# Attention matmuls of a fused attention and expert layer issued as column tiles of 32

## What was changed

Scores, keyed products, query and key projections and value projections, which were single matmuls with 128 stationary columns, are each issued as four matmuls with 32 stationary columns at column positions 0, 32, 64 and 96, over the same moving operand and into the same bank. The transposes of the maxima and of the experts' scores become matmuls against the identity, the latter in four column tiles. The transposes of 128 x 128 that remain (of the normalised input, of the outputs and of the features) stay as they are; the two halves of the input's and of the features' transposes now stand at one place in the order, with the waits of both in front, and ScalarE's copies of the former follow a step later.

```diff
--- before.py
+++ after.py
@@ -544,8 +544,10 @@
 
         def pe_project(bank, weight, half, chunks=range(CHUNKS)):
             for c in chunks:
-                last = nc.tensor.matmul(misc[bank][:], weight[:, c, half * P:(half + 1) * P], normedT[:, c, :],
-                                        start=(c == 0), stop=(c == CHUNKS - 1))
+                for j in range(P // 32):
+                    last = nc.tensor.matmul(misc[bank][32 * j:32 * j + 32, :],
+                                            weight[:, c, half * P + 32 * j:half * P + 32 * j + 32], normedT[:, c, :],
+                                            start=(c == 0), stop=(c == CHUNKS - 1), tile_position=(0, 32 * j))
             if c == CHUNKS - 1:
                 last.then_inc(s_qk_ps, 1)
 
@@ -553,13 +555,16 @@
             for i in which:
                 t = 2 * pair + i
                 for c in range(CHUNKS):
-                    last = nc.tensor.matmul(misc[bank][:, i * DIM:(i + 1) * DIM], normedT[:, c, t * P:(t + 1) * P],
-                                            wv[:, c, :], start=(c == 0), stop=(c == CHUNKS - 1))
+                    for j in range(P // 32):
+                        last = nc.tensor.matmul(misc[bank][32 * j:32 * j + 32, i * DIM:(i + 1) * DIM],
+                                                normedT[:, c, t * P + 32 * j:t * P + 32 * j + 32], wv[:, c, :],
+                                                start=(c == 0), stop=(c == CHUNKS - 1), tile_position=(0, 32 * j))
             if i == 1:
                 last.then_inc(s_v_ps, 1)
 
         def pe_max_t(bank, k):
-            nc.tensor.transpose(misc[bank][0:UNIT_HEADS * TILES, 0:P], row_max[:, k, :], ident).then_inc(s_mT_ps, 1)
+            nc.tensor.matmul(misc[bank][0:UNIT_HEADS * TILES, 0:P], row_max[:, k, :], ident, start=True, stop=True,
+                             tile_position=(0, 0)).then_inc(s_mT_ps, 1)
 
         def pe_out_t(bank):
             for t in range(TILES):
@@ -583,7 +588,10 @@
             last.then_inc(s_sc_ps, 1)
 
         def pe_expert_scores_t(bank=misc[0]):
-            nc.tensor.transpose(bank[:, 0:P], scoreT[:, 0:P], ident).then_inc(s_scT_ps, 1)
+            for j in range(P // 32):
+                last = nc.tensor.matmul(bank[32 * j:32 * j + 32, 0:P], scoreT[:, 32 * j:32 * j + 32], ident,
+                                        start=True, stop=True, tile_position=(0, 32 * j))
+            last.then_inc(s_scT_ps, 1)
 
         def pe_score(pe, tile_no, i, par, group):
 
@@ -591,15 +599,21 @@
 
             bank, back = score_place(i)
             wait(pe, s_rowmax, tile_no - back + 1)
-            nc.tensor.matmul(score_bank[bank][:], QS[0:STACK, par, head, t * P:(t + 1) * P],
-                             KS[0:STACK, par, head, :], start=True, stop=True).then_inc(s_score, 1)
+            for j in range(P // 32):
+                last = nc.tensor.matmul(score_bank[bank][32 * j:32 * j + 32, :],
+                                        QS[0:STACK, par, head, t * P + 32 * j:t * P + 32 * j + 32],
+                                        KS[0:STACK, par, head, :], start=True, stop=True, tile_position=(0, 32 * j))
+            last.then_inc(s_score, 1)
 
         def pe_keyed(pe, tile_no, i, par, group):
 
             head, t = 4 * group + i // TILES, i % TILES
             wait(pe, s_exp, tile_no - 1)
-            nc.tensor.matmul(keyed_bank[i % 2][:], KS[0:FULL, par, head, t * P:(t + 1) * P],
-                             QS[0:FULL, par, head, :], start=True, stop=True).then_inc(s_keyed, 1)
+            for j in range(P // 32):
+                last = nc.tensor.matmul(keyed_bank[i % 2][32 * j:32 * j + 32, :],
+                                        KS[0:FULL, par, head, t * P + 32 * j:t * P + 32 * j + 32],
+                                        QS[0:FULL, par, head, :], start=True, stop=True, tile_position=(0, 32 * j))
+            last.then_inc(s_keyed, 1)
 
         def pe_values_sum(t, k, par, group, bank=value_bank):
 
@@ -678,11 +692,10 @@
                 pe_values(0, 1, (0,))
             if first and at == (0, 2):
                 pe_values(0, 1, (1,))
-            if at == (0, 0) and not last and not first:
+            if at == (0, 2) and not last and not first:
                 pe.wait_ge(s_normed, TILES * (b + 2))
                 pe.wait_ge(s_attn, 4 * b - 2)
                 pe_normed_t(0)
-            if at == (0, 2) and not last and not first:
                 pe.wait_ge(s_mrest, 4 * b + 1)
                 if b > 1:
                     pe.wait_ge(s_scores, b - 1)
@@ -784,11 +797,10 @@
                 pe_max_job(pe, b + 1, 0, 0)
             if at == (13, 0) and last:
                 pe_found(pe, 0, score_bank[1])
-            if at == (14, 0) and not first:
+            if at == (14, 1) and not first:
                 pe.wait_ge(s_feats, TILES * b)
                 pe.wait_ge(s_attn, 4 * b + 2)
                 pe_feats_t(0)
-            if at == (14, 2) and not first:
                 pe.wait_ge(s_mrest, 4 * b + (4 if last else 5))
                 pe_feats_t(1)
             if at == (15, 1) and not first:
@@ -1059,8 +1071,8 @@
             if s % 4 == 0 and c == 0 and not (first and s < 8):
                 act_out(act, 4 * b + s // 4 - 2)
             if not last:
-                if at in ((0, 1), (0, 3)) and not first:
-                    act_normed_t(act, b + 1, c // 2)
+                if at in ((0, 2), (0, 3)) and not first:
+                    act_normed_t(act, b + 1, c - 2)
                 if first and at == (1, 0):
                     act_values(act, 1, 1, 1, 0)
                 if at in PART_AT:
```

## The computation

```python
x = x + _layernorm(_L0_attn_ref(_layernorm(x), Wq, Wk, Wv))     # 16 heads of 16
x = x + _layernorm(_L0_ffn_ref(_layernorm(x), ...))             # 8 experts, hidden 1024

# attention
q, k, v = x @ Wq.T, x @ Wk.T, x @ Wv.T      # q and k then get a factor that depends on the batch
weights = softmax(q k^T / sqrt(16))          # 512 x 512 for each batch and head
out = weights @ v

# expert layer: each token goes to the expert whose centroid scores highest
expert = argmax(feats @ centroids.T)
y = feats' + relu(h @ W1[expert].T + b1) @ W2[expert].T + b2    # h: layernorm with the expert's gamma, beta
out = alpha * y + (1 - alpha) * feats        # alpha = sigmoid(feats . centroid)
```

## Where the time went without the edit

| | before |
|---|---|
| median of 3 runs | 824.1 us |
| profiled execution: time / span | 824.14 / 822.0 us |
| granted TensorE clock, mean | 0.993 |
| TensorE busy | 787.8 us (96%), 4700 matmul records |
| weight loads | 445.6 us (54%) |
| VectorE busy | 588.4 us (72%) |
| ScalarE busy | 485.7 us (59%) |
| GpSimd busy | 330.7 us (40%) |
| TensorE's share of the chain that ended last | 85% |

### Its profile

One profiled execution on the slowest core, in us unless ns is written; L12 is line 12 of the kernel. 1 busy time (PEld: TensorE's weight loads), 2 busy tenths in 40 slices (PEclk: granted clock), 3 DMA queues, 4 the chain that ended last, 5 costly groups with the idle time before them and its releaser, 6 DMA issues.

```text
span 822.0 us, 14463 instructions
## 1 busy us (share of the span) xinstructions
PE 787.8 (96%) x4700; PEld 445.6 (54%) x4700; DVE 588.4 (72%) x1404; ACT 485.7 (59%) x1102; POOL 330.7 (40%) x528
## 2 busy tenths in 40 slices
PE   8799999999999999999999998899999999999994
PEld 3433333434433433433433432389999998888893
DVE  5898888888788878878878789554687544446542
ACT  2376767867777767777777667544343433454341
POOL 3112214414514514514505303335565555557532
PEclk9999999999999999999999999999999999999998
DMA  5423122222223223224114136687666796676640
GB/s 163 122 65 92 53 79 79 99 81 79 82 88 91 78 78 105 66 79 115 54 54 127 53 129 224 242 335 230 223 225 227 276 338 233 225 238 205 241 144 4
DMA packets 62659, 117.64 MB, mean 143 GB/s; under 512 B 9775, under 2 KB 48435, under 8 KB 56051
## 3 DMA queue, kind: packets, MB, share of 16 engines
q1 hardware_dynamic: 57017, 101.76, 37.2%
q0 software_dynamic: 4992, 14.43, 5.2%
q10 hardware_dynamic: 576, 0.52, 0.2%
HBM read 78.54 MB, written 13.50 MB: 112 GB/s over the span
## 4 chain that ended last, share of the span: by engine, by line
PE 85%; DVE 6%; ACT 4%; DMA 2%; issue 1%; SPq 1%; POOL 0%; POOLq 0%; DVEq 0%; ACTq 0%
PE value_bank L608 14%; PE score_bank L594 13%; PE keyed_bank L601 11%; PE score_bank L835 8%; PE misc L845 8%; PE value_bank L845 7%; PE keyed_bank L835 7%; PE misc L547 6%; DVE row_max L1258 3%; PE misc L556 3%; ACT store L1053 2%; PE misc L566 2%; PE score_bank L825 1%; DMA wqkv_room<-pack 1%; PE misc L572 1%
## 5 line engine op out<-in xcount | busy, mean ns | idle before, releaser
L1258 DVE TENSOR_REDUCE row_max<-score_bank 128x1 f32<-128x512 f32 x512 | 335.1, 680 | 77.3 <-PE score_bank L594 74.4
L1053 ACT ACTIVATE store<-keyed_bank 128x512 f32<-128x512 f32 x512 | 292.8, 599 | 135.2 <-PE keyed_bank L601 132.2
L594 PE MATMUL score_bank<-store 96*128 96x512 bf16 x512 | 194.4, 385 | 6.0 <-DVE row_max L1258 3.3
L601 PE MATMUL keyed_bank<-store 99*128 99x512 bf16 x512 | 194.1, 382 | 5.7 <-ACT store L1053 4.4
L594 PEld LDWEIGHTS score_bank<-store 96*128 96x128 bf16 x512 | 49.4, 97 | 154.6 <-DVE row_max L1258 114.0
L608 PE MATMUL value_bank<-store,values 128*32 128x512 f32 x992 | 132.1, 605 | 0.1
L601 PEld LDWEIGHTS keyed_bank<-store 99*128 99x128 bf16 x512 | 49.5, 98 | 89.8 <-ACT store L1053 61.0
L1105 ACT ACTIVATE store<-score_bank,wqkv_room 128x128 f32<-128x128 f32 x152 | 43.6, 376 | 63.2 <-PE score_bank L835 63.2
L1710 POOL TENSOR_TENSOR parts<-rest,parts 128x512 bf16<-128x512 f32 x30 | 34.7, 1156 | 96.5 <-ACT parts L1016 95.4
L845 PE MATMUL misc<-store 128*128 x304 | 68.8, 380 | 0.0
L1105 ACT ACTIVATE store<-keyed_bank,wqkv_room 128x128 f32<-128x128 f32 x128 | 36.4, 370 | 53.3 <-PE keyed_bank L835 53.3
(11 more groups left out here) (221 smaller groups left out, 1011.9 us busy)
## 6 DMA issues: line engine op xcount, KB each, us to landing
store<-w1t SPq DMA_DIRECT2D x26, 1024.0 KB, 6.5
store<-parts SPq DMA_DIRECT2D x188, 128.0 KB, 2.4
values<-w1t SPq DMA_DIRECT2D x13, 1024.0 KB, 5.3
store<-w2t SPq DMA_DIRECT2D x12, 1024.0 KB, 8.1
rows_dram<-rows SPq DMA_DIRECT2D x8, 1024.0 KB, 4.5
wqkv_room<-pack SPq DMA_DIRECT2D x39, 134.0 KB, 6.4
x_res<-x SPq DMA_DIRECT2D x9, 512.0 KB, 3.8
x_in<-x SPq DMA_DIRECT2D x7, 512.0 KB, 3.7
```

Of the source, the lines that this page charges most:

```text
L594: nc.tensor.matmul(score_bank[bank][:], QS[0:STACK, par, head, t * P:(t + 1) * P], KS[0:STACK, par, head, :], start=True, stop=True).then_ ...
L601: nc.tensor.matmul(keyed_bank[i % 2][:], KS[0:FULL, par, head, t * P:(t + 1) * P], QS[0:FULL, par, head, :], start=True, stop=True).then_i ...
L1053: nc.scalar.activation(probs[:, g % 2, j, c, :], keyed_bank[i % 2][:], ACT.Exp).then_inc(s_exp, 1)
L1258: nc.vector.reduce_max(row_max[:, k, i:i + 1], score_bank[score_place(i)[0]][:], AX).then_inc(s_rowmax, 1)
```

## Timing with the edit

The kernel now needs 0.54% less time.

The change makes the kernel faster, by far less than forecast: 819.43 us (median, 816.64 to 821.3) beside 823.43 us for the kernel before in the same runs, a ratio of 0.9946 (95% interval 0.9931 to 0.9961). The profiled execution took 820.57 us, with a span of 818.3 us and is one of the slower of its nine.

A forecast was written before the change was run, and what follows sets the result against it. TensorE was taken to bound the attention stretch, with VectorE next at 83%. Saving 30 us and giving back 10 and 3.5 left net 16 us, 14 of them at the end: 810 us, range 794 to 836.

The forecast's parts named there:

- A value sum between full-array matmuls loses 0.24 us, and column tiles throughout remove it: Attention loop: each change of array shape around a value sum costs time; 124 sums at 0.24 us give 30 us saved.
- Four bfloat16 tiles run side by side at full pace: Scores and keyed products: four column tiles assumed to take no longer than one full-array matmul.
- The way in which the time was to end slower: 1,024 scores and keyed products: tiles below full pace, 0.03 us more each, 31 us, about 839 us; chance of slower 0.22.
- The groups of transposes that stay pay the passage: Six groups of full-array transposes per batch, about 42 in all, now between column tiles: an estimated 10 us given back.
- The extra passes of the small transposes: The 32 transposes of maxima, 0.12 us each, become matmuls of two float32 passes: 3.5 us more.
- Net 16 us on TensorE (30 saved, 14 given back): TensorE's total: 30 us from value sums, less 10 us for transpose groups and 3.5 us for transposes of maxima.
- Of 16 us, 14 arrive, the rest being lost to VectorE and to later waits of the transposes that were joined: Kernel's end: 14 of TensorE's net 16 us come off; VectorE, at 83%, and the joined transposes' later waits take the rest.
- TensorE's busy time, 227.55 of 230 us before, was read as no waits: Attention stretch, 100 to 330 us: TensorE bounds the kernel, so time taken off it comes off the end until VectorE limits.
- Four instructions in place of one cost nothing: Column-tiled matmuls: no issue cost expected, since the value sum starts eight loads and matmuls within 1.00 us, near its streaming.

## Looking back

### Why the prediction had the direction right and the size wrong

Forecast were 14 us, measured 4.0 us (823.43 to 819.43 us; ratio 0.9946, interval 0.9931 to 0.9961). The cause of the gain was the one named, the time that TensorE loses each time it passes between the full array and column tiles (a passage in what follows): it fell from 3.93 to 1.60 us in a middle batch, which took 62.61 us from its first to its last matmul. The size failed in two terms. In the loop over the batches, part of the time saved is spent waiting for ScalarE's exponentials: the waits in a middle batch rose from 2.39 to 3.11 us. And the start of the kernel, of which the prediction said nothing, became slower. With everything ahead of the loop put back into the full array, and the loop left in column tiles, the kernel took 814.79 us (ratio 0.9885, interval 0.9862 to 0.9908): the loop is worth about 9 us (823.43 less 814.79), and the start in column tiles takes back 4.6 (819.43 less 814.79).

- *A value sum between full-array matmuls loses 0.24 us, and column tiles throughout remove it.* Right. In a middle batch the passage into the sum cost 0.092 and out of it 0.139 us, 0.23 together; after the change the sum takes its streaming of 0.86 us and the next score follows at once. The Trainium skill, TensorEngine Tiling (Array Packing), section Key Properties, says that changing the tiling mode drains TensorE. The trace agrees in that 0.23 us are lost at such a change and its return, and it shows no such loss between tiles of one mode, where one product follows another after 0.217 us.
- *Four bfloat16 tiles run side by side at full pace.* Right: the next product starts 0.217 us after the first of four column tiles, as it did after one matmul of 128 columns. The way in which the time was to end slower did not occur.
- *The groups of transposes that stay pay the passage.* Right: 0.11 us in and 0.155 us out, close to the 0.24 us assumed, six times a batch. The extra passes of the small transposes came as reckoned for the maxima (0.11 us each); those of the experts' scores, 0.11 us a batch, were left out of the sum.
- *Net 16 us on TensorE (30 saved, 14 given back).* Nearly right in the loop: in a middle batch passages fell from 3.93 to 1.60 us and streaming rose from 56.29 to 56.84, 1.78 us net; eight batches of that would be 14 us.
- *Of 16 us, 14 arrive, the rest being lost to VectorE and to later waits of the transposes that were joined.* Wrong in size and in the cause. A middle batch fell by 1.06 us (62.61 to 61.55), not by 1.78, since waits rose from 2.39 to 3.11 us. Keyed products that started late behind the score ahead of them make up that rise: 1.28 us of a batch before, 2.00 after. Row maxima over half of the keys took VectorE from 191.90 to 137.38 us of 230 and left the middle batch at 61.8 us, with the same 2.00. Exponentials over half of the queries took it to 59.3 us, the waits to 0.55 and the late starts to 0.21. So it is ScalarE's exponentials that hold the keyed products, of which only two banks exist. The joined transposes did not wait: in a middle batch they started 0.33 us after the keyed product ahead of them, its streaming and a passage. TensorE's own time still counts nearly in full, though: with the output transposes in column tiles as well (on data rounded to bfloat16) eight more passages and some streaming left the batch, and it fell by 1.68 us, the kernel to 810.32 (ratio 0.9821, interval 0.9772 to 0.987). TensorE's busy time, 227.55 of 230 us before, was read as no waits; the distances of the starts show 2.39 us in every 62.61.
- *Four instructions in place of one cost nothing, and nothing was said of the first 40 us.* The first held for the loop's pace (0.217 us) but not for the start, which is the term that was missing. No value sum stands there, so there was no passage to save, and in the profiled executions the first exponential came at 43.5 us for 39.8. What is shown: with TensorE's four times as many instructions an instruction transfer of 16 KB came at 18.43 us for 40.62, in the midst of the transfers that the first score waits for. In the executions where it fell there, those transfers spanned 7.5 to 7.8 us from first to last packet, in the others 6.3 to 6.6, and TensorE waited 3.2 to 3.5 us for 1.6 to 2.1. Up to the first score only 0.5 us were lost (23.66 for 23.15 us); the rest was lost behind it, where the granted clock stood at the lower level for more of the time: 0.51 from 24 to 30 us where it had been 0.93. How much goes with the clock shows in the kernel with exponentials over half of the queries, whose instructions are the same up to the first exponential: with the clock at 0.77 from 24 to 30 us and 1.00 from 30 to 40, for 0.51 and 0.83, it came at 41.3 us, 2.2 us sooner (one execution of each). Full array for the projections ahead of the first score alone gave 816.77 us, for the leading scores alone 818.0, for both 814.79; by the medians each part gives back some of the loss, but for the leading scores alone that is within the noise. Why the clock fell as it did is open, and so is how much of the rest is the transfer: putting only the projections back moved the clock's fall behind 29 us, but it then stood at 0.51 from 30 to 40 us. A warm-up of other matmuls that was to separate the two moved the clock itself and settled nothing.
- In the profiled execution batch 0 gained only 0.2 us (57.2 to 57.0). Another instruction transfer, at 55.09 us and 1.378 us long, ran beside the small transfers of row maxima, and one score waited 1.7 us for them (0.5 before). With the start in the full array batch 0 took 55.5 us.

### What to carry to other kernels

A change of TensorE's tiling shape and the return from it are worth counting as a cost of their own at every place in the program order, 0.23 to 0.27 us a pair here. It pays to keep one shape only where such changes occur; in a stretch without them, like this kernel's start, the wide form, which has a quarter of the instructions, was 4.6 us faster. A TensorE that is busy 99% of a stretch can hold waits: subtract the streaming (count times distance of starts) before taking its saved time for the kernel's. And for a change that multiplies instructions, look where the instruction transfers will fall among the transfers that something waits for.

### What the runs showed of the hardware that was not expected

Instruction transfers of 16 KB, about 1 us each (0.88 to 1.79 in the kernel after), are visible on the DMA engines as a queue of their own. Their number rose by 31 with TensorE's 7,856 more matmuls and weight loads, the only instructions that were added. The transfers that the first score waits for, 6.3 to 6.6 us long, took 7.5 to 7.8 with one in their midst. The DMA view of the kernel after between 17 and 20 us (packets, MB, share of 16 engines) shows it; before the change that queue has no row there:

```profile
q10 hardware_dynamic: 514, 0.47, 54.4%
q1 hardware_dynamic: 443, 0.41, 48.0%
q8 instruction: 1, 0.02, 2.1%
```

Column tiles of one product need not start together. In the timeline after, three tiles of a score start at 335.79 us and the fourth at 336.00, and in 129 of the kernel's 512 scores a tile starts over 0.1 us after the one that carries the semaphore's increment. In each of these the semaphore rose 0.04 us after the recorded end of the tile that started last.
